# Mixture of experts: the second group's tiles counted behind the first pair, its scatters held to later pairs, gathers paced by pairs

**Profile.** How to read it: one execution, slowest core, us unless ns; L and a number is a source line. 1 busy time by engine, 2 the same in 40 slices (tenths; PEclk the granted TensorE clock), 3 DMA queues, 4 the chain that set the end, 5 groups by cost and what they waited for, 6 DMA issues and landing times. The chain is left out here.

```text
span 2646.9 us, 43868 instructions
## 1 busy us (share of the span) xinstructions
PE 2471.0 (93%) x15059; PEld 1549.9 (59%) x15059; DVE 1965.4 (74%) x4039; ACT 1382.2 (52%) x2469; POOL 1104.1 (42%) x1090
## 2 busy tenths in 40 slices
PE   8999999999999999899999996999999999987993
PEld 4433333333333333467777775788888888865772
DVE  3777777777777774266666656999999999986256
ACT  3466666666666666544444444555555555544320
POOL 3522222222222221110000001898998989874553
PEclk9999999999999999999999998999999999988996
DMA  8543333333333421100000000000000000014795
GB/s 246 171 70 70 83 58 58 58 58 58 58 58 68 68 67 66 54 16 17 16 17 24 17 17 8 9 12 12 12 12 12 12 12 12 8 44 145 249 290 171
DMA packets 109601, 166.41 MB, mean 63 GB/s; under 512 B 15876, under 2 KB 74296, under 8 KB 106232
## 3 DMA queue, kind: packets, MB, share of 16 engines
q1 hardware_dynamic: 99064, 143.24, 21.6%
q0 software_dynamic: 6144, 16.79, 2.0%
q10 hardware_dynamic: 4224, 4.19, 0.5%
HBM read 97.66 MB, written 62.01 MB: 60 GB/s over the span
## 5 line engine op out<-in xcount | busy, mean ns | idle before, releaser
L644 ACT ACTIVATE ssm_in_dt<-att_s 128x512 f32<-128x512 f32 (+3 forms) x1280 | 610.1, 535 | 347.4 <-PE att_s L541 182.8
L733 DVE TENSOR_REDUCE att_partmax<-att_s 128x1 f32<-128x512 f32 x768 | 494.1, 685 | 111.6 <-PE att_s L515 66.3
L541 PE MATMUL att_s<-att_qs,att_ks 49*128 49x512 f32 (+3 forms) x1280 | 434.7, 420 | 16.1 <-ACT ssm_in_dt L644 13.8
L515 PE MATMUL att_s<-att_ks,att_qs 49*128 49x512 f32 (+3 forms) x1280 | 435.1, 425 | 4.7 <-DVE att_qs L723 4.6
L1787 POOL TENSOR_TENSOR ssm_cc<-ssm_cc,ssm_h 128x512 f32<-128x512 f32 x256 | 333.0, 1301 | 246.1 <-DVE ssm_h L1844 245.6
L541 PEld LDWEIGHTS att_s<-att_qs,att_ks 49*128 49x128 f32 x1280 | 207.4, 185 | 380.5 <-ACT ssm_in_dt L644 307.7
L432 POOL TENSOR_SCALAR_AFFINE_SELECT ssm_in_dt<-ssm_in_dt 128x256 f32<-128x256 f32 x256 | 104.0, 406 | 620.0 <-ACT ssm_in_dt L644 561.1
L584 PE MATMUL att_o_ps<-ssm_in_dt,att_vst 128*32 128x512 f32 (+3 forms) x2560 | 340.8, 542 | 5.3 <-ACT ssm_in_dt L644 5.3
L1802 POOL TENSOR_TENSOR ssm_out_z<-ssm_out_z,ssm_cc 128x512 f32<-128x512 f32 x256 | 337.6, 1319 | 0.1
L1727 ACT ACTIVATE ssm_cc<-ssm_c_ps,ssm_cur 128x512 f32<-128x512 f32 x256 | 199.3, 778 | 225.5 <-PE ssm_c_ps L1676 225.5
L736 DVE CUSTOM_DVE_ANT_0 att_hid<-att_s,att_hidden 128x512 bf16<-128x512 f32 (+3 forms) x512 | 238.7, 486 | 94.7 <-PE att_s L515 93.9
(11 more groups left out here) (323 smaller groups left out, 4171.7 us busy)
## 6 DMA issues: line engine op xcount, KB each, us to landing
qk_halves<-ssm_in_dt SPq DMA_DIRECT2D x64, 256.0 KB, 3.0
moe_sorted<-att_hidden SPq DMA_DIRECT2D x31, 512.0 KB, 9.7
moe_rows<-moe_sorted SPq DMA_DIRECT2D x62, 256.0 KB, 4.3
moe_answers<-moe_mixed SPq DMA_DIRECT2D x62, 256.0 KB, 3.4
att_far<-bias_tables SPq DMA_DIRECT2D x96, 136.0 KB, 8.8
att_stage_q<-qk_halves SPq DMA_DIRECT2D x96, 128.0 KB, 4.5
att_stage_k<-qk_halves SPq DMA_DIRECT2D x96, 128.0 KB, 6.0
ssm_raw<-in_w_bc SPq DMA_DIRECT2D x30, 256.0 KB, 2.6
```

Of the source, the lines that this page charges most:

```text
L515: mm = nc.tensor.matmul(s1[:, S1_BANK[at], 0:hi - lo], qs[p % 3][half(b, ROWS), I * P:(I + 1) * P], ks[p % 3][half(b, ROWS), lo:hi], start ...
L541: mm = nc.tensor.matmul(s2[:, turn % RING, 0:hi - lo], ks[p % 3][half(b, ROWS), J * P:(J + 1) * P], qs[p % 3][half(b, ROWS), lo:hi], start ...
L644: nc.scalar.activation(prob[:, b, step % 2, x * CH + lo:(x + 1) * CH], s2[:, turn % RING, 0:CH - lo], ACT.Exp, scale=1.0 / HD).then_inc(s2 ...
L733: nc.vector.tensor_reduce(most, piece, AX, ALU.max).then_inc(s1_read, 1)
```

**Old kernel.**

- time, median of 3 runs: 2643.34 us (2641.73 to 2648.4)
- the profiled execution's own time: 2648.62 us
- its span: 2646.9 us
- busy shares: PE 93%, DVE 74%, ACT 52%, POOL 42%
- the mixture: from 2369 us on
- pairs on TensorE: from 2427 to 2602 us
- DMA engines' share, 2441 to 2482 us: 0.68 (213 GB/s)
- DMA engines' share, 2482 to 2520 us: 0.93 (294 GB/s)
- DMA engines' share, 2560 to 2580 us: 0.98 (319 GB/s)

**Task.**

```python
def _L1_ffn_ref(x, wg1, bg1, wg2, bg2, We, be):
    E, K = (20, 2)
    xf = x.reshape(-1, Dv)
    h = jax.nn.gelu(xf @ wg1 + bg1, approximate=False)
    logits = (h @ wg2 + bg2)[:, :E]
    probs = jax.nn.softmax(logits, axis=-1)
    top_vals, top_idx = jax.lax.top_k(probs, K)
    gates = jnp.zeros((N, E), xf.dtype).at[jnp.arange(N)[:, None], top_idx].set(top_vals)
    def body(y, eb):
        We_e, be_e, g_e = eb
        return (y + g_e[:, None] * (xf @ We_e + be_e), None)
    ...
x = _layernorm(x + _L1_ffn_ref(...), axis=-1)
```

**Modification.** Scatters of the second group are counted from a later pair (5, over 12 pairs; before 0, over 14), those of the third from pair 19 over 15 (before 15, over 18). Each gather of the first two groups waits for a pair as well: from 35 over 10, and from 45 over 14. Those of the third wait for the last pair to be turned. TensorE counts the second group between pair 0 and pair 1 in place of ahead of pair 0.

```diff
-            def gather(h):
+            def gather(h, begin, pairs):
                 for s in range(4):
                     eng.wait_ge(mixed_stored[s], 16 * uses(PAIR_FIRST[h] + GROUP_LIST[h] // 2, s))
                 for n in range(GROUP_TILES[h]):
                     at = GROUP_FIRST[h] + n
                     after(eng, back_used, at - 5)
                     for k in range(2):
+                        after(eng, rowsT_ready, begin + pairs * (2 * n + k) // (2 * GROUP_TILES[h]))
                         nc.gpsimd.indirect_dma_start(...)
 
             scatter(0, 0, 0)
-            scatter(1, 0, 14)
-            scatter(2, 15, 18)
-            for h in range(NG3):
-                gather(h)
+            scatter(1, 5, 12)
+            scatter(2, 19, 15)
+            gather(0, 35, 10)
+            gather(1, 45, 14)
+            gather(2, PAIRS_ALL, 0)
...
             turn_rows(0)
             turn_rows(1)
-            count(1)
             eng.wait_ge(w_loaded, 160)
             eng.wait_ge(be_loaded, 48)
             at, then = columns(0), None
             for p in range(PAIRS_ALL):
+                if p == 1:
+                    count(1)
                 if p == 2:
                     turn_x(5)
```

**Effect.** The kernel needs nearly the same time, 0.42% more.

The changed kernel takes 2655.58 us (median of 9 runs, 2649.45 to 2659.8) against 2644.54 us before (10 runs, 2641.73 to 2648.4). The ratio is 1.0042, interval 1.0032 to 1.0052, so it is slower by about 11 us. The forecast was 2644 us, in a range of 2638 to 2650.

A forecast was written before the change was run, and what follows sets the result against it. The prediction took TensorE to set the pace where the change acts. A count ending 2.8 us later, less 2.2 us of late-row waits removed, gave +0.6 us, so 2644 us, range 2638 to 2650.

The forecast's parts named there:

- the count's delay: Second group's count, moved behind pair 2's preparation and pair 0's products: ends about 2.8 us later, hidden product back by the same.
- the pacing: Holding gathers apart in the mixture: takes away their bursts but not their bytes, removing 2.2 us of TensorE's waits for rows.
- The mechanism: Late count delays VectorE's placing and statistics, then ScalarE's root and copy, so the hidden product moves back 2.8 us.
- the sum: Whole kernel: 2.8 us for the later count less 2.2 us of late rows removed, +0.6 us.
- 3.6 us of late rows: TensorE's waits for loads that came late while scatters or gathers, stores and loads filled the DMA engines; 2.2 taken as removed.
- the two first loads: First loads of the second and third group, each issued behind its pair's store: waits of 1.82 and 1.84 us stay.
- The stated way to a slower end: Held second-group scatters fill full DMA stretches, both later groups' first loads land 4 us later each: 2654 us; slower 0.09.

**Why the prediction was wrong: the count's delay was under-sized, and the pacing gave nothing back.**

**Main cause.** The kernel is slower because the count of the second group moved behind pair 0, and VectorE's statistics of the last chunk stand in its queue behind the placing that needs the count. ScalarE's square root (for the layer norm) waits for the statistics, and the copy behind that root releases the next hidden product of the router, for which TensorE then waits (3.82 us in place of 0.92). Moving the count alone made the kernel before slower by a ratio of 1.0026 (1.0016 to 1.0036), about 7 of the 11 us. Moving the count and also putting those statistics ahead of the placing gave 1.0000 (0.999 to 1.0009). So nearly all of the late count's cost came through this queue order; the interval still allows 2 us. The swap was not run with the count left in place. There the product already waited 0.92 us for the same chain, so a gain of the swap of about that size may cover a remaining cost of the move. The Trainium skill, PSUM — Partial Sum Buffer, section Engine vs sequencer instructions, says that the queues of ScalarE and VectorE are strictly first in, first out; the changed kernel's trace agrees: ScalarE's root stood 6.66 us, and its copy of the turned tokens, whose input TensorE had finished at 2436.4, started behind it at 2441.82.

**The mechanism was foreseen, its size was not.** The prediction took the count to end 2.8 us later, the time that the preparation of pair 2 and the products of pair 0 had taken in the trace of before. It ended 5.1 us later, and the hidden product, which was to move back by the same 2.8 us, moved back by 5.1. This is the step that failed. Two things were left out:

- The 2.8 us were read at the clock that TensorE had reached behind the count. In the kernel before the count itself ran in the slow stretch, at 1.51 us for its twelve matmuls, and the products of pair 0 were mostly past it (1.16 and 1.03 us for four). With the order turned round both sets of products ran in it, at 1.91 us each, and preparation and products together took 4.75 us instead of 2.81: 1.9 us lost. The count ran fast (0.93 us): 0.6 won back. From 2428 to 2432 us the granted clock was 0.50, which is the 1.2 GHz level; TensorE had waited 6.45 us for the first rows shortly before. The order alone doesn't settle this: with the same order and the statistics ahead of the placing, one execution had these products at 1.09 and 1.03 us.
- Without the count between them, TensorE reached pair 2's rows before they had landed and waited 0.76 us; the count had covered that wait. In the one execution with the products at full speed this wait was 0.30 us, in the three with them slow 0.63 to 0.76; whether the wait kept the clock low wasn't tested.

**A term was missing altogether.** The wait before the hidden product grew from 0.92 to 3.82 us, and the product ran partly at the low level, with a granted clock of 0.66 from 2441 to 2446 us, and took 3.61 us instead of 1.96. That is 1.65 us more, on the path; the sum had no such term. With the count moved alone it was 3.63 us; with the wait removed as well it was 2.10 us, at a granted clock of 1.00. Together 5.1 + 1.65 = 6.8 us against the 2.8 of the sum (the wait itself lies inside the 5.1). The Trainium skill, TensorE: Matmul & The Clock Gate, Part 1: The HAM clock gate, says that the throttled state is the default, and activity releases it; the low clock behind the waits of 6.45 and 3.82 us agrees. Behind the 0.92 us of the kernel before the clock stayed at 1.00.

**The pacing was booked as a gain of 2.2 us and was none.** The reasoning was that holding the gathers apart would remove part of 3.6 us of late rows. TensorE's waits for rows stayed at 13.6 us (13.7 before). Without the first rows, pair 2's and the first loads of the two later groups, 2.9 of the 3.6 us were left, but this is no gain of the pacing: the two kernels that held nothing and moved only the count, or the count and the statistics, had 2.2 and 2.6 us, and the four others with something held 3.2 to 3.9. With gathers and scatters both held and the count left in place, the kernel was slower by 1.0012 (1.0004 to 1.0021), about 3 us. Gathers alone gave 1.0016 (1.0002 to 1.0029), scatters alone 1.0012 (0.9998 to 1.0025); which of the two costs more isn't settled. The bytes are the same and the DMA engines were at 1.00 of their time in the stretch from 2560 us, which may be why a change of order won nothing there; no run varied it. What the traces show of the cost is the third group's first load, which sits on the path. In the kernel before, GpSimd's last gather had gone out 4.8 us ahead of it and it landed in 2.97 us. With something held and the count in place or covered, an indirect DMA went out 1.4 to 2.2 us ahead of it, and it landed in 4.1 to 5.0 us, so that TensorE waited 3.0 to 3.9 us instead of 1.84. The changed kernel's own trace is an exception (2.94 us), and the gap was not varied alone, so this cause of the wait is supported and not shown. The longer wait also cost the clock in three of the four: behind it the granted clock was 0.50 to 0.59 for 4 us, and the next two pairs took 6.5 to 7.6 us instead of 4.83. Wait and clock together come to 2.8 us with the gathers alone held and 4.3 us with the scatters alone held, about the 3.0 and 3.8 us by which the mixture grew; in the fourth, both held and the count in place, the wait alone (1.3 us more) comes near its 1.6 us. The prediction had neither: it left the two first loads as they were.

**The stated way to a slower end** came near in its sum (2654 us), but by chance: it had the first loads of the two later groups cost 4 us more each. In the changed kernel's trace neither cost more (waits of 1.77 and 1.81 us, 1.82 and 1.84 before); in the four other kernels with something held the second cost 1 to 2 us of wait. The rest came from the count.

**What stays open.** The parts add up in the times (6.9 + 3.2 = 10.1 of 11 us), but one trace each shows only 6.1 us more in the mixture, and the 6.8 us up to the end of the hidden product cover that. The other 5 us are not in the tail, which took 40.9 us in both. They may be the holding's part: the changed kernel's trace has neither the longer wait for the third group's first rows nor the low clock behind it. The profiled execution of the kernel before took 2648.62 us, 4 above its median, and that of the changed kernel 2652.24 us, 3 below its median, so this pair of traces understates the difference. With one trace for each kernel none of this is shown.

**What to carry to other kernels.**

Before an instruction is moved later on one engine, list what stands behind its reader in that reader's queue, and behind their readers in turn: the cost is what is held up, not what is moved. Here one swap on VectorE made up for the move. Durations read after TensorE's clock has risen are not those of the same instructions ahead of that point, so when work changes places across it, price both at the clock of their new place. A longer wait can cost twice, by itself and by the clock of the work behind it. And spacing transfers out won nothing here, with the DMA engines at 0.98 to 1.00 of their time; it may have put one just ahead of the load that the next stage waits for.

**What the runs showed of the hardware.**

- Some waits of TensorE cost more than themselves. Behind waits of 3.82 and 3.85 us four matmuls took 3.61 and 3.63 us instead of 1.96, at a granted clock of 0.66 over the 5 us around them; behind waits of 0.85 to 1.47 us they took 1.95 or 1.96 us. Behind waits of 2.97, 3.43 and 3.88 us for the third group's first rows the next two pairs took 6.50, 7.58 and 6.51 us, and behind 3.16 and 1.84 us they took 4.83.
- The clock rose at different times behind the first rows of the mixture with the same instructions on TensorE: pair 0's products took 1.91 us each in the changed kernel, and 1.09 and 1.03 us in one execution of the changed kernel with a swap on VectorE.
- A 256 KB load of sorted rows landed in 2.8 to 3.0 us where GpSimd's last indirect DMA lay 3.9 to 4.8 us back, and in 4.1 to 5.0 us in four of the five kernels where it lay 1.4 to 2.2 us back.
